# V's projection shares three PSUM banks with the transposes of q, k, p and o

## The edit

V's projection no longer has a bank of its own. Bank 6 joins banks 2 and 3, and all uses, in TensorE's order, take turns in the three. A use waits for the copy of the use three before it, not two, and V's projection waits by the same rule in place of a wait for V's copy of the unit before. Nothing else is touched.

```diff
--- before.py
+++ after.py
@@ -129,7 +129,7 @@
         last_o = t2[:, 1, :, :]
 
         ps = ctx.enter_context(nc.psum_tensor("ps", [128, 8, 512], F32))
-        P_BANK, T_BANK, S_BANK, W1B = (0, 1, 6), (2, 3), 4, ps[:, 7, :]
+        P_BANK, T_BANK, S_BANK, W1B = (0, 1), (2, 3, 6), 4, ps[:, 7, :]
 
 
 
@@ -227,18 +227,18 @@
             T_USES += [("q", n), ("k", n)]
             if n == LN_AT:
                 T_USES.append(("ln", n))
-            T_USES += [("p", n), ("o", n)]
+            T_USES += [("p", n), ("v", n), ("o", n)]
             if n == LNB_AT:
                 T_USES.append(("lnb", n))
-        T_LAGS = {"q": T_LAG, "k": T_LAG, "p": P_LAG, "o": O_LAG}
-        T_COPIED = {"q": cq, "k": ck, "p": cp, "o": co, "ln": clf, "lnb": clb}
+        T_LAGS = {"q": T_LAG, "k": T_LAG, "p": P_LAG, "v": V_LAG, "o": O_LAG}
+        T_COPIED = {"q": cq, "k": ck, "p": cp, "v": v_copied, "o": co, "ln": clf, "lnb": clb}
 
         def t_bank(kind, n):
-            return T_BANK[T_USES.index((kind, n)) % 2]
+            return T_BANK[T_USES.index((kind, n)) % 3]
 
         def t_free(e, g, kind, n):
 
-            i = T_USES.index((kind, n)) - 2
+            i = T_USES.index((kind, n)) - 3
             while True:
                 k2, n2_ = T_USES[i % len(T_USES)]
                 g2 = g + i // len(T_USES)
@@ -246,9 +246,11 @@
                     done, total = g2 - 1, BODIES
                 else:
                     done, total = unit(g2, n2_, T_LAGS[k2]) + 1, NUNITS
-                if done <= total:
+                if g2 < 0:
+                    return
+                if 0 < done <= total:
                     break
-                i -= 2
+                i -= 3
             wait(e, T_COPIED[k2], done)
 
         GATE_AT = {(1, 0): (1, 3), (1, 1): (2, 3), (7, 1): (0, 2)}
@@ -441,7 +443,7 @@
 
                 lag = V_LAG if kind == 2 else 0
                 u, h, t = unit(g, n, lag), half(n, lag), tslot(n, lag)
-                bank = ps[:, P_BANK[kind], :]
+                bank = ps[:, t_bank("v", n) if kind == 2 else P_BANK[kind], :]
                 if kind < 2:
                     if b == 0 and n < 2:
                         pe.wait_ge(wsplit_lo, layer * 6 + (2 * n + kind + 1))
@@ -449,7 +451,7 @@
                 else:
                     if u % (UPB * BATCH) < 2:
                         pe.wait_ge(wsplit_lo, u // (UPB * BATCH) * 6 + 5 + h)
-                    wait(pe, v_copied, u)
+                    t_free(pe, g, "v", n)
                 lhs = (xh[:, t * 128:t * 128 + 128], xh[:, t * 128:t * 128 + 128], xl[:, t * 128:t * 128 + 128])
                 rhs = (chunk(wqkv_hi, kind, h), chunk(wqkv_lo, kind, h), chunk(wqkv_hi, kind, h))
                 for i in range(3):
@@ -762,7 +764,7 @@
 
                             wait(act, vw_ready[T % 2], (T // 2 - 1) * 128)
                             wait(act, vw_edge[1 - T % 2], (T // 2 - 1 + T % 2) * 32)
-                        nc.scalar.activation(v_sb[:, T % TILES, par, :], ps[:, P_BANK[2], :], ACT.Copy).then_inc(v_copied, 1)
+                        nc.scalar.activation(v_sb[:, T % TILES, par, :], ps[:, t_bank("v", n), :], ACT.Copy).then_inc(v_copied, 1)
                     if n % 2 == 0:
                         if n < UPB - 2 and now:
                             high_part(g, b, n // 2 + 1)
```

## What the kernel has to compute

```python
def attn_layer(x, Wqkv, qs, ksc, Wo):            # x: (8, 512, 128), float32
    q, k, v = split(x @ Wqkv, 3)                 # 16 heads of 64
    q, k = l2norm(q) * qs, l2norm(k) * ksc
    q = q * cos * scale + rotate_half(q) * sin * scale
    k = k * cos / scale + rotate_half(k) * sin / scale
    out = local_attention(q, k, v)               # windows of 32 queries, 64 keys
    return out @ Wo

def ffn_layer(x, g, bln, W1, b1, W2, b2):
    xn = layernorm(x) * g + bln
    a, gate = split(xn @ W1 + b1, 2)             # 341 columns each
    return a * gelu(gate) @ W2 + b2

for i in range(6):
    x = attn_layer(shift_tokens(x), ...) + x
    x = ffn_layer(shift_tokens(x), ...) + x
return x0 + causal_attention(layernorm(x0)) + x  # x starts as layernorm(x0)
```

## Where the time went without the edit

| | before |
|---|---|
| median of 3 runs | 3584.65 us |
| profiled execution | 3575.18 us |
| span in its profile | 3573.3 us |
| granted TensorE clock, mean | 0.985 |
| TensorE busy (matmul) | 3172.1 us, 89% |
| VectorE busy | 2922.0 us, 82% |
| GpSimd busy | 2874.6 us, 80% |
| ScalarE busy | 2586.0 us, 72% |
| chain that ended last | PE 49%, issue 18%, ACT 16%, DVE 12%, POOL 4% |

### Profiler output for the unedited kernel

How to read it: one execution, slowest core, us unless ns; L and a number is a source line. 1 busy time by engine, 2 the same in 40 slices (tenths; PEclk the granted TensorE clock), 3 DMA queues, 4 the chain that set the end, 5 groups by cost and what they waited for, 6 DMA issues and landing times.

```text
span 3573.3 us, 157676 instructions
## 1 busy us (share of the span) xinstructions
PE 3172.1 (89%) x64656; PEld 2544.7 (71%) x64656; DVE 2922.0 (82%) x6588; ACT 2586.0 (72%) x4953; POOL 2874.6 (80%) x2552
## 2 busy tenths in 40 slices
PE   3899998999898999899999899899898899999968
PEld 2777777777677777777777777777677777777745
DVE  7788889888788888788888788888788988888856
ACT  3677777777677778677777677777777777777745
POOL 5998888888788888788888788888888888888700
PEclk9999999999999999999999999999999999999999
DMA  2123222222222222222222222222222222222201
GB/s 87 50 70 88 62 62 64 69 71 76 71 62 62 68 64 65 81 62 63 69 69 65 80 66 62 62 68 65 83 63 64 60 77 64 62 62 62 73 25 39
DMA packets 165670, 235.35 MB, mean 66 GB/s; under 512 B 44006, under 2 KB 64996, under 8 KB 164196
## 3 DMA queue, kind: packets, MB, share of 16 engines
q1 hardware_dynamic: 164964, 225.30, 24.1%
HBM read 21.75 MB, written 2.10 MB: 7 GB/s over the span
## 4 chain that ended last, share of the span: by engine, by line
PE 49%; issue 18%; ACT 16%; DVE 12%; POOL 4%; DVEq 0%; ACTq 0%; DMA 0%; POOLq 0%
PE ps L456 13%; PE ps L463 11%; PE ps L501 5%; PE ps L481 5%; PE ps L575 5%; PE ps L540 4%; ACT qk L696 3%; PE ps L513 3%; DVE t L913 2%; ACT sq L694 2%; DVE roots L939 2%; ACT qT L728 2%; ACT L719 2%; POOL qk L1187 2%; DVE o_sb L1033 1%
## 5 line engine op out<-in xcount | busy, mean ns | idle before, releaser
L1187 POOL TENSOR_TENSOR qk<-qk,rot 128x512 f32<-128x512 f32 x768 | 985.3, 1283 | 139.2 <-ACT qk L696 131.6
L1190 POOL TENSOR_TENSOR qk<-qk,t 128x512 f32<-128x512 f32 x768 | 987.1, 1285 | 81.1 <-DVE t L913 23.3
L1200 POOL TENSOR_TENSOR qk<-qk,roots 128x512 f32<-128x512 f32 x768 | 786.6, 1046 | 10.8 <-DVE roots L985 7.0
L694 ACT ACTIVATE sq<-ps 128x512 f32<-128x512 f32 x768 | 455.4, 593 | 423.2 <-PE ps L456 420.3
L913 DVE TENSOR_TENSOR t<-ps,rot 128x512 f32<-128x512 f32 x768 | 527.2, 686 | 264.9 <-ACT qk L696 258.2
L456 PE MATMUL ps<-wqkv_hi,xh 128*128 128x512 f32 x1152 | 567.7, 493 | 23.7 <-DVE t L913 10.1
L922 DVE TENSOR_REDUCE roots<-sq 128x8 f32<-128x512 f32 x768 | 518.4, 675 | 0.0
L501 PE MATMUL ps<-vw,pT 64*32 64x64 f32 x24576 | 357.6, 224 | 156.7 <-issue 154.4
L463 PE MATMUL ps<-ident,qk 128*128 128x128 f32 x3072 | 468.6, 275 | 25.2 <-POOL qk L1200 11.2
L463 PEld LDWEIGHTS ps<-ident,qk 128*128 128x128 f32 x3072 | 384.7, 142 | 138.5 <-issue 25.0
L754 ACT ACTIVATE pT<-ps 128x512 f32<-128x512 f32 x384 | 228.8, 596 | 328.2 <-PE ps L463 327.1
(11 more groups left out here) (117 smaller groups left out, 6377.8 us busy)
## 6 DMA issues: line engine op xcount, KB each, us to landing
vw<-v_sb SPq DMA_DIRECT2D x1152, 128.0 KB
vw<-v_sb SPq DMA_DIRECT2D x768, 64.0 KB, 2.0
wqkv_raw<-L_ffn_Wqkv SPq DMA_DIRECT2D x6, 1536.0 KB, 6.8
qk<-L_attn_X SPq DMA_DIRECT2D x16, 256.0 KB, 2.7
wo_sb<-L_ffn_Wo SPq DMA_DIRECT2D x6, 512.0 KB, 3.9
out<-t SPq DMA_DIRECT2D x8, 256.0 KB, 2.3
w_raw<-L_ffn_W SPq DMA_DIRECT2D x6, 341.0 KB, 6.9
w_sb<-L_ffn_W SPq DMA_DIRECT2D x12, 57.0 KB
```

Source lines behind the costliest of these rows:

```text
L694: nc.scalar.activation(sq[:, kind, :], x, ACT.Square).then_inc(squared, 1)
L1187: nc.gpsimd.tensor_tensor(x, x, cos, ALU.mult).then_inc(cos_done, 1)
L1190: nc.gpsimd.tensor_tensor(y, y, t2[:, s, kind, :], ALU.add).then_inc(summed, 1)
L1200: nc.gpsimd.tensor_tensor(x, x, r, ALU.mult).then_inc(normed, 1)
```

## A guess before measuring

TensorE, busy 89% of the span, was taken to set the pace. Savings of 16 us, about 9 us and most of 6.6 us, together about 31 us, less 6 us given back, led to 3560 us, range 3546 to 3579 us.

## Measured

Run time went down by 0.51%.

The changed kernel takes 3564.22 us, the median of six runs (3554.41 to 3569.56), against 3580.26 us for six runs of the kernel before. The ratio is 0.9949, with a 95% interval of 0.9927 to 0.9971: faster by 0.5%, or 18 us of the time before (the two medians lie 16 us apart). The profiled execution took 3554.41 us, its span is 3552.5 us, 20.8 us less than before.

A forecast was written before the change was run, and what follows sets the result against it.

The forecast's parts named there:

- p's transposes: Step after the GELU: they run inside the pause, saving their own length, 0.39 us in some 40 waits, 16 us.
- short waits: Rest of the waits for q's copy, such as 0.18 us before the layer norm's transposes: an older bank gives about 9 us.
- the waits for o's copy: Waits on oT, 6.6 us, mostly go too, since q then follows V's copy.
- given back: Unexplained pauses inside attention matmuls, 154.4 us in 112 cases, may end at the same moment; 6 us taken off.
- the pause after the GELU: ScalarE comes late, p's transposes idle 1.76 us; the wait moves behind them, before V's projection, and isn't removed.
- The way to a slower kernel: Unexplained attention pauses grow by 0.15 us in each of 112, giving 3602 us; slower by over 0.3% had chance 0.05.

The follow-up runs named there:

- all of the change but p's part: Changed kernel, with p's transposes waiting again for what they waited for with two banks and all other uses by the new rule; ratio 0.9957 to the kernel before.
- p's part alone: Changed kernel, with all transposes but p's waiting again for what they waited for with two banks; ratio 0.9970 to the kernel before.

## Afterwards

### Why the prediction was right, and where its terms were wrong

The prediction was 3560 us, 25 us faster than before; measured were 3564.22 us, and a ratio of 0.9949 (0.9927 to 0.9971) or 18 us. Its sum was 16 us for p's transposes, which run inside a pause of the step after the GELU, 9 us for short waits, 6.6 us for the waits for o's copy, less 6 us given back in the pauses inside attention with V.

The main cause is that TensorE waits less for ScalarE to empty PSUM banks. With three banks and V among them, but with all transposes held back by the two-bank rule, the kernel took 0.9997 of the time before (0.9985 to 1.0009): no gain is left. Nothing else in the change, the place of V included, has an effect that can be measured. The waits of the transposes for q's and o's copies, 81.7 us before, became 33.5 us (27.8 us before V's projection, 5.7 us before p's transposes).

That the pause after the GELU is not removed but filled was right: V's projection now waits for the same copy of q. The prediction sized what goes into the pause by four transposes, 0.39 us, or 16 us over some 40 bodies (the trace has 45 such waits). In the profiles the scores of this step start 0.54 us sooner, and the step is 0.39 us shorter, since the pauses inside attention with V that follow grew by 0.17 us there. That this last number is the one forecast is luck: more was saved, and a part of it was lost again. With this part alone the kernel took 0.9970 of the time before (0.9955 to 0.9985), 11 us less.

The term of the short waits was too small. The prediction read them off the idle time, 0.18 us before the layer norm's transposes, and had 9 us for them. With all of the change but p's part the kernel took 0.9957 (0.9941 to 0.9972), 15 us less: at least as much as the part that was held for the main one. The idle time is counted from the modelled end of the transposes before, 0.60 us after their start, but transposes that don't wait are followed by the next work 0.35 to 0.44 us after their start. From k's transposes to the layer norm's it was 0.78 us and became 0.43 us: 0.35 us saved where 0.18 us were shown. Over 48 bodies that is 17 us.

The waits for o's copy are gone, as forecast, but the profile shows no gain from them: the step in which all of them stood took 10.96 us before and 11.02 us after.

The term of what is given back was too small as well, and this is why a sum with savings that were too low came out too fast. The two parts alone make 11 and 15 us, both together 18. The intervals are some 5 to 8 us wide to either side, so that the three numbers could still add up; but the profiles show a part that is given back. The prediction took off 6 us for the pauses inside attention with V, for which the profile names no releaser. They grew from 154.4 to 167.9 us, 13.5 us. Per body, up to the scores of the steps that the change shortens, 0.81 us are saved (39 us in 48 bodies); 0.46 us (22 us) are left at its end. Of the difference, 0.17 us went into such pauses in the step after the GELU, and 0.18 us into those of the step two later, where nothing was saved. So the terms were wrong in opposite directions, and that the total came out near is in part luck.

Of the six profiles, one each, the three kernels that fill the pause after the GELU (the changed one, the one with p's part alone, and one that puts V's projection there) have 165 to 168 us of these pauses, the three that don't (the kernel before, and two with p's old wait put back) 154 to 157 us. They are the supply of TensorE's instructions: they lie 256 instructions apart or a multiple of it, and none is left when scores and attention with V use half as many matmuls of twice the columns. In that pair of kernels, which leaves out part of the scores and outputs, the same change is worth 92.6 us (3433.79 to 3341.21 us). This doesn't mean that 75 us are given back in the real kernel. In the pair both stages are also shorter, by some 180 us in all, and the waits that the change can remove are longer from the start, 146.5 us against 81.7 us. That the pauses of the real kernel let ScalarE catch up, so that TensorE pays either for its instructions or for its banks, fits these numbers but isn't shown. How much of the difference each of these accounts for stays open.

The way to a slower kernel that the prediction named was that each of the 112 pauses grows by 0.15 us (17 us). Their sum did grow, by 13.5 us, but in another way: there are 126 of them, and their mean went from 1.38 to 1.33 us. The gain ahead of it was larger.

If four transposes in the pause save their length, more work in it should save more. That was not borne out in full. With two banks as before and V's projection, 0.8 us, issued ahead of p's transposes in the step after the GELU, this step was 0.60 us shorter but the body only 0.24 us, and the kernel took 0.9959 (0.9945 to 0.9972). The transposes of o then started 0.66 us after p's, later than without a wait: by the two-bank rule they need k's copy. And the step two later took 0.28 us longer, 0.18 us of it in the same pauses inside attention with V.

### What to carry to other kernels

Buffers that are handed out in turns, in the order of an in-order engine, cost a wait wherever one evacuating engine comes late. One buffer more in the turn moves most of the waits that cost time to an older copy, and here it shortened two steps of eight clearly; a use whose predecessor stays the same gains nothing, as the second layer norm's transposes. V's projection, which had a buffer to itself, lost nothing by joining (0.9997 with the old waits put back), since its new wait stood ahead of it in the same queue already. Size such a wait by starts, here against the same pair of instructions without the wait, not by the idle time that the profile prints, which begins at a modelled end. Where an engine runs many tiny instructions, look for pauses without a releaser and count the instructions between them before giving such a gain its full length.

### What the runs showed of the hardware

TensorE ran out of instructions in a straight stream of small matmuls: 112 pauses inside attention with V in 3573 us, 1.4 us long in the mean and 8.2 us at most, all of them a multiple of 256 instructions apart (within 3, semaphore waits counted too), 154 us in all. It went on 1.4 us (median) after the end of a packet of 16,384 bytes of the instruction queue. Halving the matmuls in two of its stages, with the same columns, took all of these pauses away; it shortened the two stages themselves too, from 0.77 to 0.46 us and from 0.78 to 0.63 us, and the kernel before became 4.5% faster by both (ratio 0.955, 0.9526 to 0.9575), though part of the scores and outputs is left out there.
